# A tail written out per engine behind the edge stage of a five-layer graph attention kernel

## What was changed

The shared loop of positions now ends with the last gathered group. Behind it TensorE, ScalarE and VectorE each run a function `tail` of their own, in which the order of the remaining work is written out. TensorE does each softmax piece before the next group's sum, pieces 2 and 3 back to back. VectorE weighs group 197 before it adds group 195, and adds group 196 between pieces 1 and 2 without weighing. From group 199 on, the order is to weigh a group and add the one before. ScalarE makes the one-hots up to group 199 before the exponentials. Nothing is computed that was not computed before. The lines left out of the diff are moved unchanged.

```diff
@@ -233,7 +233,7 @@
             with eng.Fori(0, ITERS) as it:
                 for k in range(RING):
                     body(it * RING + (RING + k), k, it + 1, it * 2 + (2 + k // BQ))
-            for q in range(QUADS - RING, QUADS + LAG + 1):
+            for q in range(QUADS - RING, QUADS):
                 body(q, q % RING, q // RING, q // BQ)
@@ -312,6 +312,8 @@
                 last()
 
         SM = 4
+        REST = QUADS - LAG
+        FINAL = BLOCKS - 1
@@ -808,30 +810,45 @@
                         last.then_inc(s_qe, 1)
                     a = summed(q)
                     if a is not None:
...
-                        last.then_inc(s_agg, 1)
+                        sum_group(a, b)
                     k, m = piece(slot, n)
                     if k is not None:
                         softmax_piece(k, m, 1 - slot // BQ)
+
+                def tail():
+
+                    softmax_piece(0, FINAL, FINAL % 2)
+                    sum_group(REST, 0)
+                    softmax_piece(1, FINAL, FINAL % 2)
+                    sum_group(REST + 1, 1)
+                    softmax_piece(2, FINAL, FINAL % 2)
+                    softmax_piece(3, FINAL, FINAL % 2)
+                    for a in range(REST + 2, QUADS):
+                        sum_group(a, a % 2)
+
+                def sum_group(a, b):
+                    ta = tiles_of(a, mybir.EngineType.PE)
+                    pe.wait_ge(s_ohf, l * QUADS + a + 1)
+                    pe.wait_ge(s_wm, l * QUADS + a + 1)
+                    if not is_first(a, 2):
+                        pe.wait_ge(s_add, l * QUADS + a - 1)
...
+                    last.then_inc(s_agg, 1)
                 queries(l)
                 positions(pe, body)
+                tail()
@@ -924,6 +941,11 @@
+                def exponents(m):
+                    act.wait_ge(s_smd, l * (SM * BLOCKS) + SM * m + 3)
+                    act.activation(fade4[:, 1, :], fade4[:, 0, :], ACT.Exp)
+                    act.activation(aT[:], aT[:], ACT.Exp).then_inc(s_sme, 1)
@@ -937,17 +959,21 @@
                     k, m = piece(slot, n)
                     if k == 3:
-                        act.wait_ge(s_smd, l * (SM * BLOCKS) + SM * m + 3)
-                        act.activation(fade4[:, 1, :], fade4[:, 0, :], ACT.Exp)
-                        act.activation(aT[:], aT[:], ACT.Exp).then_inc(s_sme, 1)
+                        exponents(m)
                     a = summed(q + 1)
                     if a is not None:
                         onehot(ohf, a, 1 - b, turn + 1 + b, None if is_first(a, 2) else l * QUADS + a - 1).then_inc(s_ohf, 1)
+                def tail():
+                    for a in range(REST + 1, QUADS):
+                        onehot(ohf, a, a % 2, a, l * QUADS + a - 1).then_inc(s_ohf, 1)
+                        if a == REST + 3:
+                            exponents(FINAL)
                 queries(l)
                 positions(act, body)
+                tail()
@@ -1350,20 +1376,63 @@
                         dve.drain().then_inc(s_add, 1)
                     if a is not None and aslot % BQ == 0 and not is_first(a):
 
...
+                        fade_sums(a)
                     k, m = piece(slot, n)
                     if k is not None:
                         softmax_piece(k, m, 1 - slot // BQ)
                     if slot % BQ == 6:
                         keep_part(l, n)
+                def fade_sums(a):
...
+                    dve.drain()
+
+                def weigh(a):
+                    slot, b = a % RING, a % 2
+                    w = weight[:, slot // BQ, (slot % BQ) * 4 * H:(slot % BQ + 1) * 4 * H].rearrange(
+                        "p (s h) -> p s h", h=H)
+                    dve.wait_ge(s_agg, l * QUADS + a - 1)
+                    dve.tensor_tensor(
+                        wmsg[:, b, :, 0:D].rearrange("p s (h c) -> p s h c", h=H),
+                        rows[:, slot, :, D:ROW].rearrange("p s (h c) -> p s h c", h=H),
+                        w.rearrange("p s (h c) -> p s h c", c=1).broadcast_to((P, 4, H, HD)), ALU.mult)
+                    dve.tensor_copy(wmsg[:, b, :, D:AW], w).then_inc(s_wm, 1)
+
+                def add(c):
+                    ts = tiles_of(c, mybir.EngineType.DVE)
+                    dve.wait_ge(s_agg, l * QUADS + c + 1)
+                    for i in range(2):
+                        window = acc_[:, at(ts[2 * i], 2), :].rearrange("p a c -> p (a c)")
+                        last = dve.tensor_tensor(window, window, ps[:, 4 + 2 * (c % 2) + i, 0:2 * AW], ALU.add)
+                        if i == 0:
+                            dve.drain()
+                    dve.drain().then_inc(s_add, 1)
+
+                def tail():
+                    par = FINAL % 2
+                    weigh(REST)
+                    softmax_piece(0, FINAL, par)
+                    weigh(REST + 1)
+                    add(REST - 1)
+                    softmax_piece(1, FINAL, par)
+                    add(REST)
+                    softmax_piece(2, FINAL, par)
+                    weigh(REST + 2)
+                    add(REST + 1)
+                    softmax_piece(3, FINAL, par)
+                    for a in range(REST + 3, QUADS):
+                        weigh(a)
+                        add(a - 1)
+                        if a == QUADS - BQ:
+                            fade_sums(a)
+                    add(QUADS - 1)
                 queries(l)
                 positions(dve, body)
+                tail()
```

More of the change, by code:

```diff
@@ L832, in body @@
                         softmax_piece(k, m, 1 - slot // BQ)
+                def tail():
[14 more added lines that the diff above has]
+                    for i in range(2):
+                        bank = ps[:, 4 + 2 * b + i, :]
+                        pe.matmul(bank[:, AW:2 * AW], identb[:], zeros[:], start=True, stop=True)
+                        pe.matmul(bank[:, 0:AW], ohf[:, b, 2 * i, :], wmsg[:, b, 2 * i, :],
+                                  start=False, stop=True, skip_group_check=True)
+                        on = nc.s_assert_within(
+                            ta[2 * i + 1] - ta[2 * i], 0, 1,
+                            skip_runtime_bounds_check_because="a step moves on by one tile at most")
+                        last = pe.matmul(bank[:, at(on * AW, AW)],
+                                         ohf[:, b, 2 * i + 1, :], wmsg[:, b, 2 * i + 1, :],
+                                         start=False, stop=True, skip_group_check=True)
+                    last.then_inc(s_agg, 1)
                 queries(l)
                 positions(pe, body)
+                tail()
             layers(pe, edges_, output_, project_, between_)
@@ L1364, in body @@
                         keep_part(l, n)
+                def fade_sums(a):
+                    t0 = tiles_of(a, mybir.EngineType.DVE)[0]
+                    msgs = acc[:, at(t0), 0:D].rearrange("p a (h c) -> p (a h) c", h=H)
+                    exps = acc[:, at(t0), D:AW].rearrange("p a h -> p (a h)")
+                    dve.tensor_tensor(msgs, msgs, fade[:].rearrange("p (h c) -> p h c", c=1
+                                                                   ).broadcast_to((P, H, HD)), ALU.mult)
+                    dve.tensor_tensor(exps, exps, fade[:], ALU.mult)
+                    dve.drain()
```

## What the kernel has to compute

```python
def hgt_conv(x, src, dst, ntype, etype, Wk, Wq, Wv, Wa, pri, att, msg, skip):
    k = typed_linear(x, ntype, Wk).reshape(n, H, HD)      # q and v alike
    kw = typed_linear_heads(k[src], etype, att)
    a = jnp.sum(kw * q[dst], axis=-1) * pri[:, etype].T / np.float32(np.sqrt(HD))
    amax = jax.ops.segment_max(a, dst, num_segments=n)
    ae = jnp.exp(a - amax[dst])
    w = ae / jax.ops.segment_sum(ae, dst, num_segments=n)[dst]
    m = typed_linear_heads(v[src], etype, msg) * w[:, :, None]
    h = jax.ops.segment_sum(m, dst, num_segments=n).reshape(n, D)
    h = typed_linear(h, ntype, Wa)
    alpha = jax.nn.sigmoid(skip)[ntype][:, None]
    return h * alpha + x * (jnp.float32(1.0) - alpha)
...
for l in range(L):
    h = hgt_conv(h, src, dst, ntype, etype, Wk[l], ...)
...
x = _layernorm(x + h, axis=-1)
```

## Where the time went without the edit

| what | us |
|---|---|
| measured, median of 3 (6562.27 to 6564.55) | 6564.51 |
| the profiled execution | 6574.42 |
| its span in the trace | 6572.6 |
| busy over the span: VectorE | 4999.5 (76%) |
| TensorE matmuls | 4637.7 (71%) |
| GpSimd | 4217.1 (64%) |
| ScalarE | 4035.7 (61%) |
| last layer, weighing of group 196 starts | 6391.32 |
| last layer, the last add of the stage starts | 6429.95 |
| weighing to weighing in closing steps (6421.23, 6423.06) | 1.83 |
| one-hot to one-hot on ScalarE in closing steps (6418.19, 6420.34) | 2.15 |
| first layer: SyncE waits for VectorE's end of the stage (L289) | 38.2 |

### One profiled run, no edit

How to read it: one execution, slowest core, us unless ns; L and a number is a source line. 1 busy time by engine, 2 the same in 40 slices (tenths; PEclk the granted TensorE clock), 3 DMA queues, 4 the chain that set the end, 5 groups by cost and what they waited for, 6 DMA issues and landing times.

```text
span 6572.6 us, 170183 instructions
## 1 busy us (share of the span) xinstructions
PE 4637.7 (71%) x33358; PEld 3960.5 (60%) x33359; DVE 4999.5 (76%) x14613; ACT 4035.7 (61%) x10576; POOL 4217.1 (64%) x4606
## 2 busy tenths in 40 slices
PE   7766666697666666976666678666666886666663
PEld 6665565576565555765565667556555665665652
DVE  6777777777777777777777777777777778777776
ACT  3566666545666665466666654766666447666661
POOL 1577777526777774377777734777777247777761
PEclk9888888798888887988888889888888888788887
DMA  6433333353333333533333335333333443333331
GB/s 224 138 107 106 106 106 107 98 235 96 107 107 107 106 107 111 218 100 106 106 106 107 107 137 190 102 106 107 106 107 107 165 160 107 106 106 106 105 96 39
DMA packets 306122, 783.84 MB, mean 119 GB/s; under 512 B 105711, under 2 KB 138836, under 8 KB 304948
## 3 DMA queue, kind: packets, MB, share of 16 engines
q0 software_dynamic: 196560, 537.00, 28.6%
q1 hardware_dynamic: 109028, 241.62, 9.8%
HBM read 573.87 MB, written 195.88 MB: 117 GB/s over the span
## 4 chain that ended last, share of the span: by engine, by line
PE 28%; DVEq 20%; issue 18%; DVE 17%; POOL 9%; DMA 5%; ACT 2%; ACTq 1%; POOLq 0%; SPq 0%
POOL rows L524 9%; DVEq L1350 7%; DVEq L1340 5%; PE ps L644 5%; DMA rows<-table,idx_now 4%; PE ps L821 4%; PE ps L805 3%; PE ps L826 3%; PE ps L668 3%; DVEq L258 3%; PE ps L655 2%; PE ps L638 2%; DVE prod L1334 2%; DVE oh L1228 1%; PE ps L820 1%
## 5 line engine op out<-in xcount | busy, mean ns | idle before, releaser
L524 POOL DMA_INDIRECT rows<-table,idx_now x4095 | 3981.8, 972 | 1390.4 <-issue 1153.7
L919 ACT ACTIVATE prod<-iota_n,dloc 128x128 bf16<-128x128 f32 x6240 | 1983.5, 389 | 20.9 <-issue 1.8
L820 PE MATMUL ps<-zeros,identb 128*128 128x132 bf16 x2080 | 514.9, 248 | 1509.8 <-DVE wmsg L1312 1247.9
L805 PE MATMUL ps<-qn,ohT 128*128 x8320 | 1444.8, 327 | 81.3 <-issue 59.7
L805 PEld LDWEIGHTS ps<-qn,ohT 128*128 128x128 f32 x8320 | 1266.5, 232 | 161.7 <-issue 145.1
L820 PEld LDWEIGHTS ps<-zeros,identb 128*128 128x128 bf16 x2080 | 224.7, 108 | 1685.8 <-issue 1567.9
L924 ACT ACTIVATE ohf<-prod,ones 128x512 f32<-128x512 bf16 x1040 | 750.6, 722 | 747.9 <-PE ps L826 667.5
L821 PE MATMUL ps<-wmsg,ohf 128*128 128x132 f32 x4160 | 1120.0, 358 | 0.0
L1308 DVE TENSOR_TENSOR wmsg<-rows,weight 128x512 f32<-128x512 f32 x1040 | 721.7, 694 | 343.9 <-issue 311.2
L826 PE MATMUL ps<-wmsg,ohf 128*128 128x132 f32 x4160 | 975.5, 323 | 0.0
L1334 DVE TENSOR_TENSOR prod<-ps,rows 128x512 f32<-128x512 f32 x1040 | 715.1, 688 | 284.0 <-DMA rows<-table,idx_now 155.5
(11 more groups left out here) (165 smaller groups left out, 5417.4 us busy)
## 6 DMA issues: line engine op xcount, KB each, us to landing
table<-rows SPq DMA_DIRECT2D x245, 768.0 KB, 3.3
stage<-table SPq DMA_DIRECT2D x8320, 1.0 KB
rows<-table,idx_now POOLq DMA_INDIRECT x4095
rows<-in_node_type SPq DMA_DIRECT2D x5, 2613.0 KB, 10.6
rows<-stage SPq DMA_DIRECT2D x65, 128.0 KB
out<-h SPq DMA_DIRECT2D x1, 3072.0 KB
rows<-in_node_type SPq DMA_DIRECT2D x5, 512.0 KB, 4.4
idx_row<-row_of SPq DMA_DIRECT2D x65, 0.5 KB
```

The costliest lines, as they stand in the source:

```text
L524: pool.indirect_dma_start(out=rows[:, slot, j, :], out_offset=None, in_=table, in_offset=bass.IndirectOffsetOnAxis(ap=idx_now[:, half, c:c ...
L805: last = pe.matmul(ps[:, 2 + b, j * P:(j + 1) * P], ohT[:, b, j, :], qn[:, at(ts[j]), :].rearrange("p a c -> p (a c)"), start=True, stop=True)
L820: pe.matmul(bank[:, AW:2 * AW], identb[:], zeros[:], start=True, stop=True)
L919: act.activation(squares[:, turn % 2, j * P:(j + 1) * P], iota_n[:], ACT.Square, bias=dloc[:, at(4 * q + j)], scale=-1.0)
```

## Measured

Faster: a run takes 0.55% less time than it did.

The kernel after the change takes 6527.58 us (median, 6526.03 to 6531.68), the one before 6564.51 us (6562.27 to 6565.89). The ratio is 0.9945, with a 95% interval of 0.9931 to 0.9960: 37 us faster, 26 to 45 by the interval.

The account below looks back on a forecast made before the run. Behind each layer's last gathered group, VectorE and TensorE handing work in turn set the time; 7.6 us of waits less new ones leave about 4.1 us a layer, five layers 20.5: 6564.5 - 20.5 = 6544.0 us, range 6532 to 6556.

Parts of the forecast that it names:

- The mechanism: End of each layer's edge stage: of VectorE's 8.1 us of waits for four softmax products, 7.6 us go.
- the term for new waits: Per layer's tail: adds of 196, 198, 199 cost about 0.6, 1.1, 0.8 us; register loads and one-hots 1 us.
- The closing steps: Six steps ending each layer's edge stage keep order and pace, so about 4.1 us a layer stay saved.
- The rival that would have made the kernel slower: TensorE at lower clock through six closing steps costs 5.2 us a layer, 6570.0 us; chance of slower 0.04.

## Review

### Why the direction was right and the size too small

**The cause.** TensorE's order makes the gain. With the tail written out but every engine in its old order the kernel took 6562.56 us against 6563.79 (ratio 1.0002, 0.9992 to 1.0011). With nothing but TensorE's four softmax products moved ahead of the sum of their position it took 6529.54 (ratio 0.9954, 0.9938 to 0.9971), where the whole change had 0.9945 (0.9931 to 0.9960). With VectorE's new order, but the products of pieces 0 and 1 behind a sum, it took 6559.09 (ratio 0.9992, 0.9983 to 1.0002). VectorE's part of the change adds nothing that can be measured; in the traces the swap alone has the shorter tails (a tail runs from the last dot product of a layer's edge stage to the end of the stage), 173.1 us for five layers against 177.7 with the whole change and 208.0 before. ScalarE's order is no part of the change: the kernel before, too, makes the one-hot of group 199 (6400.45) ahead of the exponentials (6408.20) and that of 200 (6410.03) behind them.

**The mechanism** was forecast: VectorE's waits for a softmax product that TensorE puts behind a group's sum would go, and they did. In the last layer the four waits were 1.77, 1.87, 2.17 and 2.29 us, 8.10 in all, and are 0.41 us after. The forecast had 7.6 us of them going; 7.7 went. The forecast's remark that a sum holds TensorE for 2.28 us before a product may start tells only half of how the wait arises. The timeline of the kernel before, last layer, shows the other half around piece 1 (the input of its product, the weighing of group 197, the sum of 197, the product):

```profile
6396.33 0.39 DVE L1256 TENSOR_SCALAR ends<-same_step,mT 128x32 f32<-128x32 f32 x2
...
6397.79 0.17 DVE L1312 COPY wmsg<-weight 128x16 f32<-128x16 f32 x1
...
6398.06 0.27 PE L820 MATMUL ps<-zeros,identb 128*128 128x132 bf16 x1 [3.30 <-issue]
...
6400.34 0.38 PE L780 MATMUL ps<-ends,same_head 128*4 128x64 f32 x2
```

VectorE has the input of the product (L1256) ready at 6396.72. TensorE has been idle for 3.30 us when it begins the sum at 6398.06: the sum waits in the code for a weighing that VectorE does only after its part of piece 0 and ends at 6397.96, and the product, whose input was ready 1.3 us before the sum began, waits behind it until 6400.34. So an engine stood idle with ready work second in its line. The Trainium skill, page TensorE: Matmul & The Clock Gate, section The mechanism, says that matmuls start and end strictly in the order of the program; this trace agrees, with those 1.3 us of idle before the sum. After the change the product starts at 6351.96, 0.55 us behind its input (6351.02 + 0.39).

**The step that failed** is the term for new waits, 3.5 us a layer. The forecast charged 0.6, 1.1 and 0.8 us for the adds of groups 196, 198 and 199, said to stand close behind their own sums, and 1 us for register loads and one-hots. Measured in the last layer are 2.13 us. Waiting for sums takes 1.01 of them where 2.5 was charged: 0.75 before the add of 198, 0.26 before that of 199, and nothing before that of 196, whose sum had ended at 6352.04 when the add began at 6355.31. This add has 0.60 us of idle time in front of it, but the profile puts that down to issue; that it equals the 0.6 charged for a sum is luck. With the 0.52 us inside the add of group 195 the issue gaps come to 1.12 us, against the 1 us allowed. In the other four layers the 0.52 is not there, the adds of 198 wait 0.44 to 0.46 us, and that of 199 waits visibly in one layer only (0.24).

From the weighing of group 196 to that of 201 the last layer saves 5.6 us (24.20 to 18.58) where 4.1 was forecast, and all five together 28.4 us (119.06 to 90.67). With 1.8 us more in the steps behind, the tails save 30.2 us, against 20.5 forecast.

**The closing steps**, in which VectorE weighs a group and adds the one before, kept their pace for the most part, as forecast: a weighing to the next takes 1.83 us after (6369.21 to 6371.04) as before. The forecast put any gain there at nothing, and 1.8 us came: from the weighing of group 201 to the end of the stage the five layers took 77.7 us before and 75.9 after. Before, the step from group 202 to 203 was longer in every layer (2.70, 2.17, 2.68, 2.69 and 2.06 us), as the add in it, of group 201, waited for its sum; after, it is so in two layers (2.65 and 2.56). The rival that would have made the kernel slower, TensorE at the lower clock through all six closing steps and 6570 us, did not come: the granted clock is 1.00 from 6369 on.

**The range** ended at 6532 us and the time is 6527.58. The 30.2 us of the tails alone would give 6534.3, inside the range; that the time left it hangs on the other 7 us, which lie outside the tails. They can't be told from the spread between executions: the interval of the gain is 26 to 45 us, and the profiled executions of the kernel before and of the written-out tail in its old order have 6364.6 and 6352.0 us outside the tails, with the same order of work. The swap of TensorE's order alone gained 34.3 us, with tails 34.9 us shorter, and so shows none outside them that can be measured. Whether the whole change has a small effect there stays open.

### What to carry to other kernels

Where two engines hand work to and fro, look for an engine that sits idle in front of one task while the next in its line is ready; put first what the other engine will wait for, and try that swap alone before rewriting the other engine's order. When laying out a new order by durations, check for each wait that you charge when the work it waits for ends: here the sums were charged 2.5 us a layer, and 1.01 us came in the last layer, as one of the three had ended over 3 us before its add. A run with the new form and the old order tells how much of a difference is the order, and how much is spread between executions.

### What the runs showed that was not expected

TensorE's clock came back sooner after the change. Last layer of the kernel before, a late and the last stretch of the tail; columns are the stretch, its length, busy us of PE, PEld, DVE, ACT and POOL with counts, then the granted clock, the DMA share and GB/s:

```profile
6412.00:6418.00 6.00, 4.15 (x21) 3.65 (x21) 4.51 (x14) 3.98 (x11) 0.00 (x0) 0.55 0.00 0
6418.00:6430.40 12.40, 7.83 (x62) 6.61 (x60) 9.53 (x26) 8.85 (x22) 0.00 (x0) 1.00 0.01 3
```

Two pairs of sum matmuls of the kernel before, one on each side of the rise:

```profile
6416.46 0.75 PE L821 MATMUL ps<-wmsg,ohf 128*128 128x132 f32 x2
...
6417.46 0.44 PE L821 MATMUL ps<-wmsg,ohf 128*128 128x132 f32 x2
```

The same after the change:

```profile
6365.23 0.75 PE L840 MATMUL ps<-wmsg,ohf 128*128 128x132 f32 x2
...
6366.26 0.44 PE L840 MATMUL ps<-wmsg,ohf 128*128 128x132 f32 x2
```

The second pair of each starts 26 us behind the weighing of group 196 before, and 17 us behind it after. Ahead of the rise after, the products of piece 3, the sums of groups 198 and 199 and the first half of that of 200 had followed each other from 6359.73 on with gaps of under 0.3 us. What the earlier clock is worth was not tried. Most closing steps take VectorE's 1.83 us either way; how much of the 1.8 us gained there is due to the clock stays open.
